# Clearing two tables in 22 small transfers from SyncE, and finishing attention sums one half of the model width at a time

## The diff under test

The five transfers of ScalarE go away. SyncE issues instead, after each of the 20 context pieces of batch 1, one part of the clearing: 15 parts of the expert table (75 rows of each of 128 partitions, so 5 rows a part, mark column and all as zeros), then, once all 15 have landed, the two sum tables, and 5 parts that write the marks (4 bytes each) over the zeros.

In attention the loop over the width's halves `d` becomes the outer one in `weighted_sum`, so that half 0 is finished before half 1 starts in each step; TensorE waits for `acc` half by half. VectorE scales half 0 ahead of `turn_over`, subtracts it and scales half 1 behind it, and subtracts half 1 where it subtracted both before, in the next step.

```diff
@@ -212,6 +212,8 @@
     return sum(PIECE_LOADS[k % 2:k + 1:2])
 
 
+ROW_PARTS, MARK_PARTS = 15, PIECES - 15
+assert SP_ % ROW_PARTS == 0 and CAP % MARK_PARTS == 0
 PIECE_AT = {0: {}, 1: {}}
 for _k in range(PIECES):
     PIECE_AT[0].setdefault(15 + _k // 2, []).append(_k)
@@ -379,7 +381,7 @@
         s_split, s_chi = sem("s_split"), sem("s_chi")
         s_pads, s_seen = sem("s_pads"), sem("s_seen")
 
-        s_z, s_zero = sem("s_z"), sem("s_zero")
+        s_z, s_zero, s_mark = sem("s_z"), sem("s_zero"), sem("s_mark")
         s_xin = [sem("s_xin0"), sem("s_xin1")]
         s_res, s_gw, s_fw, s_xnt = sem("s_res"), sem("s_gw"), sem("s_fw"), sem("s_xnt")
 
@@ -476,7 +478,30 @@
             sp.dma_start(gate_w[:], gate_t.rearrange("(c p) e -> p c e", p=128)).then_inc(s_gw, 16)
             for j in range(2):
                 sp.dma_start(x1_pair[0:S, j], x[j]).then_inc(s_xin[j], 16)
-            context(1)
+
+            def zero_part(k):
+
+                if k < ROW_PARTS:
+                    part = slice(k * SP_ // ROW_PARTS, (k + 1) * SP_ // ROW_PARTS)
+                    sp.dma_start(xn_rows[0:DUMP].rearrange("(p r) d -> p r d", p=128)[:, part],
+                                 row[:, 0:1].to_broadcast([128, SP_ // ROW_PARTS, RW])).then_inc(s_zero, 16)
+                else:
+                    part = slice((k - ROW_PARTS) * CAP // MARK_PARTS, (k - ROW_PARTS + 1) * CAP // MARK_PARTS)
+                    sp.dma_start(xn_rows[0:DUMP, D:D + 1].rearrange("(p r) d -> p (r d)", p=E)[:, part], empty[:, part].bitcast(F32),
+                                 allow_slow_non_contiguous=True).then_inc(s_mark, 16)
+
+            def zero_sums(n):
+                sp.dma_start(moe_sum[n].rearrange("(p r) d -> p r d", p=SUMP),
+                             row[0:SUMP, 0:1, 0:D].to_broadcast([SUMP, (NTOK + CAP) // SUMP, D])).then_inc(s_zero, 16)
+
+            sp.wait_ge(s_z, 2)
+            for k in range(PIECES):
+                context(1, [k])
+                if k == ROW_PARTS:
+                    sp.wait_ge(s_zero, 16 * ROW_PARTS)
+                    for n in range(2):
+                        zero_sums(n)
+                zero_part(k)
             with sp.Fori(1, PAIRS) as i:
                 for j in range(2):
                     context(2 * i + j)
@@ -723,17 +748,11 @@
                     sc.wait_ge(s_nmx, b + 1)
                     nc.scalar.activation(ex[0:S], logit_ps[0:S], ACT.Exp, bias=nmx[0:S], scale=1.0, accum_out=esum[0:S]).then_inc(s_ex, 1)
 
-            def zero_tables():
-
-                sc.wait_ge(s_z, 2)
-                groups = xn_rows[0:DUMP].rearrange("(p r) d -> p r d", p=128)
-                sc.dma_start(groups[:, :, 0:D], row[:, 0:1, 0:D].to_broadcast([128, SP_, D])).then_inc(s_zero, 16)
-                sc.dma_start(groups[:, :, D + 1:RW], row[:, 0:1, 0:E].to_broadcast([128, SP_, E])).then_inc(s_zero, 16)
-                sc.dma_start(xn_rows[0:DUMP, D:D + 1].rearrange("(p r) d -> p (r d)", p=E), empty.bitcast(F32),
-                             allow_slow_non_contiguous=True).then_inc(s_zero, 16)
-                for n in range(2):
-                    sc.dma_start(moe_sum[n].rearrange("(p r) d -> p r d", p=SUMP),
-                                 row[0:SUMP, 0:1, 0:D].to_broadcast([SUMP, (NTOK + CAP) // SUMP, D])).then_inc(s_zero, 16)
+            def weighted_high(i, j, g, c):
+
+                w = group_width(g)
+                sc.wait_ge(s_uscale, (2 * i + j) * NG * DC + g * DC + c + 1)
+                nc.scalar.activation(ut_hi[:, c, g * 256:g * 256 + w], acc[:, c, 0:w], ACT.Copy).then_inc(s_uhi, 1)
 
             def probs_high(i, s):
 
@@ -769,15 +788,10 @@
                         fill_hi(f)
                     for at, a in events_at(s, first):
                         if a in PV and PV[a][3] == KC:
-                            j, g, _, _ = PV[a]
-                            w = group_width(g)
                             for c in range(DC):
-                                sc.wait_ge(s_uscale, (i + at) * 2 * NG * DC + (j * NG + g) * DC + c + 1)
-                                nc.scalar.activation(ut_hi[:, c, g * 256:g * 256 + w], acc[:, c, 0:w], ACT.Copy).then_inc(s_uhi, 1)
+                                weighted_high(i + at, *PV[a][0:2], c)
                     if s < STEPS:
                         probs_high(i, s)
-                    if first and s == 2:
-                        zero_tables()
                     for at, a in events_at(s, first):
                         if a - 1 in Y_STEP:
                             j = Y_STEP[a - 1]
@@ -939,7 +953,8 @@
                 if stage_no == 0:
 
                     if isinstance(b, int) and b == 0:
-                        dve.wait_ge(s_zero, 80)
+                        dve.wait_ge(s_zero, 16 * (ROW_PARTS + 2))
+                        dve.wait_ge(s_mark, 16 * MARK_PARTS)
                         dve.wait_ge(s_const, 7)
                     after(s_yfree, b + 2)
                     link(nc.vector.bn_stats(stats[0:S, 0], x1_pair[0:S, j]))
@@ -1039,22 +1054,20 @@
                 dve.wait_ge(s_inv, n + 1)
                 nc.vector.transpose(inv_t[:, 0:m], row_inv[:, 0:m].unsqueeze(2).to_broadcast([128, m, QB])).then_inc(s_invt, 1)
 
-            def scaled(i, j, g):
+            def scaled(i, j, g, c):
 
                 n, w = (2 * i + j) * NG + g, group_width(g)
                 dve.wait_ge(s_invt, n + 1)
-                for c in range(DC):
-                    dve.wait_ge(s_accfull, n * DC + c + 1)
-                    nc.vector.tensor_tensor(acc[:, c, 0:w], acc[:, c, 0:w], inv_t[:].rearrange("p k q -> p (k q)")[:, 0:w],
-                                            ALU.mult).then_inc(s_uscale, 1)
-
-            def weighted_low(i, j, g):
+                dve.wait_ge(s_accfull, n * DC + c + 1)
+                nc.vector.tensor_tensor(acc[:, c, 0:w], acc[:, c, 0:w], inv_t[:].rearrange("p k q -> p (k q)")[:, 0:w],
+                                        ALU.mult).then_inc(s_uscale, 1)
+
+            def weighted_low(i, j, g, c):
 
                 n, w = (2 * i + j) * NG + g, group_width(g)
-                for c in range(DC):
-                    dve.wait_ge(s_uhi, n * DC + c + 1)
-                    cols = slice(g * 256, g * 256 + w)
-                    nc.vector.tensor_tensor(ut_lo[:, c, cols], acc[:, c, 0:w], ut_hi[:, c, cols], ALU.subtract).then_inc(s_accfree, 1)
+                dve.wait_ge(s_uhi, n * DC + c + 1)
+                cols = slice(g * 256, g * 256 + w)
+                nc.vector.tensor_tensor(ut_lo[:, c, cols], acc[:, c, 0:w], ut_hi[:, c, cols], ALU.subtract).then_inc(s_accfree, 1)
 
             def turn_over(i, s):
 
@@ -1079,7 +1092,7 @@
                         largest_half(i, s, 0)
                     for at, a in events_at(s, first):
                         if a in UT_LOW:
-                            weighted_low(i + at, *UT_LOW[a])
+                            weighted_low(i + at, *UT_LOW[a], 1)
                     if s < STEPS:
                         if tile_subs(s) > 2:
                             largest_half(i, s, 1)
@@ -1093,11 +1106,15 @@
                     for at, a in events_at(s, first):
                         if a in SUM_AT:
                             sums(i + at, *SUM_AT[a])
+                    for at, a in events_at(s, first):
+                        if a in PV and PV[a][3] == KC:
+                            scaled(i + at, *PV[a][0:2], 0)
                     if s < STEPS:
                         turn_over(i, s)
                     for at, a in events_at(s, first):
                         if a in PV and PV[a][3] == KC:
-                            scaled(i + at, *PV[a][0:2])
+                            weighted_low(i + at, *PV[a][0:2], 0)
+                            scaled(i + at, *PV[a][0:2], 1)
                     for f in fills[1:2]:
                         fill_lo(f)
                     for at, a in events_at(s, first):
@@ -1328,12 +1345,13 @@
                     w = group_width(g)
                     if c0 == 0:
 
-                        pe.wait_ge(s_accfree, i * 2 * NG * DC + (j * NG + g) * DC + 1)
                         pe.wait_ge(s_plo, i * STEPS + j * TILES + GROUPS[g][-1] + 1)
                         if g == 0:
                             pe.wait_ge(s_split, (2 * i + j + 1) * PIECES)
-                    for c in range(c0, c1):
-                        for d in range(DC):
+                    for d in range(DC):
+                        if c0 == 0 and not (isinstance(i, int) and i == j == g == d == 0):
+                            pe.wait_ge(s_accfree, i * 2 * NG * DC + (j * NG + g) * DC + d)
+                        for c in range(c0, c1):
                             cols = slice(d * 128, (d + 1) * 128)
                             ins = products(acc[:, d, 0:w], [(c_hi[:, j, c, cols], c_lo[:, j, c, cols],
                                                              pt_hi[g % 2][:, c, 0:w], pt_lo[g % 2][:, c, 0:w])],
```

## The program it belongs to

```python
x = x + tanh(g_xattn[0]) * xattn(layernorm(x), ctx)          # x 8x100x256, ctx 8x1444x256
    q = (x @ Wq) * 128**-0.5; k = ctx @ Wk; v = ctx @ Wv     # 16 heads of 128
    attn = softmax(q @ k.T); return (attn @ v) @ Wo
x = x + tanh(g_ffn[0]) * moe(layernorm(x))
    topk_w, topk_idx = top_k(softmax(x @ gate_w.T), 6)       # weights scaled to sum 1
    buf[e, pos] += x[token]    where pos < C = 150           # 64 experts, 150 slots each
    eo = (silu(buf @ w_gate.T) * (buf @ w_up.T)) @ w_down.T
    y[token] += eo[e, pos] * weight
    return y + shared_swiglu(x)
```

## Baseline

| | before |
|---|---|
| median of the timed runs | 1489.51 us |
| profiled execution, time / span | 1485.09 / 1483.5 us |
| mean granted TensorE clock, share of full speed | 0.944 |
| TensorE / VectorE / ScalarE / GpSimd busy | 1265.1 / 979.8 / 652.2 / 763.0 us |

### Its profile

The page is one execution under the profiler, slowest core; times in us unless marked ns, Lnnn a source line. Parts: engine busy times, 40 slices in busy tenths (PEclk is TensorE's granted clock), DMA queues, the critical chain, the costliest instruction groups (busy, mean ns, idle before and its releaser), DMA issues.

```text
span 1483.5 us, 44394 instructions
## 1 busy us (share of the span) xinstructions
PE 1265.1 (85%) x17040; PEld 954.7 (64%) x17040; DVE 979.8 (66%) x2468; ACT 652.2 (44%) x1652; POOL 763.0 (51%) x637
## 2 busy tenths in 40 slices
PE   7530599999899899989989998998997989999992
PEld 6320477787676677757657776766775766666661
DVE  5320477778767868876776887678678357666661
ACT  4210355435334444533443453344244237776771
POOL 3420245455355566535556653556433428787783
PEclk9865799999999999999999999999999999999996
DMA  6489601111010121101012110101100359999984
GB/s 210 119 233 134 59 19 33 36 31 34 17 41 22 32 61 32 33 18 41 23 36 56 34 36 12 43 22 47 42 27 1 98 139 198 227 222 221 219 200 89
DMA packets 134114, 118.66 MB, mean 80 GB/s; under 512 B 46894, under 2 KB 123922, under 8 KB 133922
## 3 DMA queue, kind: packets, MB, share of 16 engines
q1 hardware_dynamic: 86587, 84.22, 20.5%
q10 hardware_dynamic: 31638, 15.09, 7.4%
q0 software_dynamic: 15696, 16.74, 6.8%
HBM read 83.35 MB, written 32.62 MB: 78 GB/s over the span
## 4 chain that ended last, share of the span: by engine, by line
PE 32%; DVE 25%; DMA 12%; issue 12%; ACTq 5%; SPq 5%; ACT 4%; POOL 4%; DVEq 1%; POOLq 0%
PE ps L1225 19%; PE ps L1323 11%; DMA moe_sum<-eo,xe 7%; DVE ps L1006 6%; DVE pt L1065 3%; ACT probs L766 2%; ACTq L731 2%; DVE neg_max L1021 2%; ACTq L732 2%; DMA wd<-in_ed_t 2%; DVE ps L1048 2%; DVE ut_lo L1057 2%; DVE row_inv L1037 2%; DMA raw<-in_ctx_cols 2%; POOL pt_lo L592 1%
## 5 line engine op out<-in xcount | busy, mean ns | idle before, releaser
L592 POOL TENSOR_TENSOR pt_lo<-pt,pt_hi 128x1536 bf16<-128x1536 f32 (+1 forms) x104 | 311.3, 2994 | 426.7 <-ACT pt_hi L746 422.3
L1225 PE MATMUL ps<-pt_hi,c_hi 128*128 128x256 f16 (+1 forms) x1152 | 323.8, 281 | 47.4 <-DVE ut_lo L1057 47.4
L1225 PE MATMUL ps<-pt_lo,c_hi 128*128 128x256 bf16 (+1 forms) x1152 | 323.1, 280 | 0.0
L1225 PE MATMUL ps<-pt_hi,c_lo 128*128 128x256 f16 (+1 forms) x1152 | 322.8, 280 | 0.0
L766 ACT ACTIVATE probs<-ps,neg_max 128x361 f32<-128x361 f32 x400 | 219.2, 561 | 220.3 <-DVE neg_max L1021 220.3
L1323 PE MATMUL ps<-ct_hi,q_hi 128*32 128x361 f16 x3200 | 264.5, 320 | 13.7 <-ACT probs L766 10.0
L1323 PE MATMUL ps<-ct_lo,q_hi 128*32 128x361 bf16 x3200 | 263.6, 319 | 0.0
L1323 PE MATMUL ps<-ct_hi,q_lo 128*32 128x361 f16 x3200 | 263.4, 318 | 0.0
L1065 DVE STREAM_TRANSPOSE pt<-probs 128x1536 f32<-128x1536 f32 (+1 forms) x104 | 176.7, 1700 | 127.0 <-POOL pt_lo L592 74.8
L746 ACT ACTIVATE pt_hi<-pt 128x1536 f16<-128x1536 f32 (+1 forms) x104 | 148.8, 1430 | 186.1 <-DVE pt L1065 186.1
L677 POOL DMA_INDIRECT moe_sum<-eo,xe x128 | 196.6, 1536 | 65.7 <-issue 31.9
(11 more groups left out here) (173 smaller groups left out, 2604.1 us busy)
## 6 DMA issues: line engine op xcount, KB each, us to landing
wgu<-in_egu_t SPq DMA_DIRECT2D x64, 352.0 KB
raw<-in_ctx_rows SPq DMA_DIRECT2D x376, 32.0 KB, 1.7
raw<-in_ctx_cols SPq DMA_DIRECT2D x64, 180.5 KB, 2.3
xe<-xn_rows SPq DMA_DIRECT2D x64, 150.6 KB
xn_rows<-row ACTq DMA_DIRECT2D x1, 9600.0 KB
wd<-in_ed_t SPq DMA_DIRECT2D x64, 88.0 KB
wd<-in_ed_t SPq DMA_DIRECT2D x64, 64.0 KB
xn_rows<-row ACTq DMA_DIRECT2D x1, 2400.0 KB
```

What stands on the lines that cost most here:

```text
L592: nc.gpsimd.tensor_tensor(pt_lo[g % 2][:, :, off:off + m], pt[:, :, 0:m], pt_hi[g % 2][:, :, off:off + m], ALU.subtract).then_inc(s_plo, 1)
L1225: ins = nc.tensor.matmul(dst, l, r, start=first and n == 0, stop=last and n == len(steps) - 1)
```

## A guess before measuring

The prediction took TensorE to bound the attention stage wherever nothing holds it up. Clearing 69 us plus sums 28 us made 97 us, so 1489.5 - 97 = 1392 us, range 1368 to 1420.

## Timing with the edit

The kernel now needs 4.6% less time.

The changed kernel takes 1423.65 us (median of 9 runs, 1416.63 to 1428.1) against 1489.97 us of the kernel before beside it; the ratio is 0.9541, with a 95% interval of 0.9507 to 0.9574. That is 66 us less, where 97 were forecast; the time lies 3.65 us above the forecast range.

What follows compares the result with a forecast made beforehand.

Steps and rivals of the forecast that it cites:

- ScalarE's transfers are the stall: Attention stage: ScalarE issues three transfers from 84.26 to 164 us; TensorE waits 74.3 us for its next activation's split.
- 74 less 5: Clearing moved off ScalarE: 74 us gained, 5 taken off for context pieces that arrive late behind a part.
- the clearing fits between the context pieces: SyncE's queue in batch 1: about 110 us left for clearing that took the other queue at most 80 us.
- the 28 us for the sums: Attention sums: most of TensorE's 26 waits for the last subtraction from `acc`, 36.2 us, vanish; 28 us counted.
- strongest way to end slower: Parts delay context pieces, 74 us return; scaling makes scores wait 0.7 us in 48 groups: about 1523 us; slower 0.03.
- the 69 us of the clearing: Gain booked for taking the clearing's transfer issues off ScalarE onto SyncE's queue: 69 us.

## Afterwards

### Why the forecast of 1392 us missed: one gain arrived, the other only changed its name

**The main cause.** Nearly all of the 66 us comes from the clearing. With the clearing alone moved to SyncE, and the sums as before, the kernel went from 1500.31 to 1432.40 us on one chip, 67.9 us; the changed sums added 6.0 us there. With the sums alone changed, and the clearing as before, the time was 0.9993 of the kernel before (0.9958 to 1.0027).

**The forecast that ScalarE's transfers are the stall was right.** ScalarE stood in the issue of its last four transfers from 84 to 164 us (the forecast called them three, as one row holds two), and no other engine had work left after about 92 us. With the transfers on SyncE's queue TensorE is busy for all of 80 to 160 us, and the first attention output comes at 232.69 us instead of 299.70, 67 us earlier, where 74 less 5 were forecast.

**The forecast that the clearing fits between the context pieces was right for the table and wrong for the rest.** The 15 parts cost nothing that TensorE's rows show. The two sum tables and the marks, put ahead of the seventeenth context piece, held GpSimd for 17.04 us and TensorE for 8.2 us. With the sum tables beside earlier pieces and the marks behind the last one, that wait was gone and the first output came at 224.35 us.

**The step that failed is the 28 us for the sums.** The forecast took a wait of TensorE, for the last subtraction from `acc`, as time that comes back when the wait goes, and put no price on what VectorE and ScalarE do later for it. The wait did go: from 34.9 to 7.1 us between the first and the seventh output. But the scores of a later step need the exponentials, and those need VectorE's reductions and turn-over, which come no earlier: VectorE's queue holds the same work in either order, and in the steps with routing and row sums it runs nearly without gaps, 11.94 us of work in the 13 us from 664 to 677 us of the changed kernel. In the 8 us ahead of each of TensorE's 18 waits of over 0.4 us for the exponentials VectorE was busy for 0.84 to 0.93 of the time, against 0.77 over the stretch. So the wait for the exponentials rose from 9.7 to 33.2 us, TensorE's idle time fell by 4.1 us only, and the stretch shrank from 768.6 to 767.4 us. In place of 28 us the sums brought 4.1 us there, and 6.0 us in the timed runs on one chip. The Trainium skill, on its page "PSUM — Partial Sum Buffer" (section "Engine vs sequencer instructions"), says that VectorE's queue is strictly first in, first out; the trace agrees in those 13 us, where the instructions start in the program's order, with 1.73 us of turn-over only behind 1.03 us of spreading the row sums.

**A smaller part of the shortfall lies behind attention, where the forecast expected no change.** The profile of the changed kernel has its eighth output 69.5 us earlier, but takes 321.0 us from there to the end, against 309.1 us before. The rows show TensorE's clock at 0.50 for some 20 us of it, and at 1.00 at that place before. Of the eleven profiles of this kernel and its variants the two without the drop take 308.3 and 309.1 us from the eighth output on, the nine with it 316.8 to 326.4 us. An estimate from these figures: without the drop the profiled execution would have taken about 1415 us (1427.34 less 11.9), inside the forecast range, and the 28 us of the sums would be missing all the same. How many of the timed runs have the drop is not known.

**That it is VectorE's work, and not its order,** shows in two trials. Scaling half 0 behind the turn-over again, as before the change, gave 20.1 us of waits for `acc` and 22.2 us for the exponentials, 42.3 together, against 40.3 with the change and 44.6 before it; on one chip its median was 6.6 us lower, none of them between the outputs. Taking the row sums out of later batches took 83.8 us off VectorE's busy time in that stretch and 44.2 us off the stretch (10.5 of them busy time of TensorE, at a granted clock of 1.00 instead of 0.98), and then the changed sums saved 12.7 us of TensorE's idle time (31.1 to 18.5) instead of 4.1. Even then it was not 28: with VectorE relieved the kernel before waited only 18.6 us for `acc`.

**The forecast's strongest way to end slower**, context pieces held back and scores delayed by the scaling, did happen in part: 8.2 us of waiting at one piece, and the waits that came back at the exponentials. Together they stayed far below the 67 us.

**Its range was too narrow** for a sum of two gains of which one hung on the next limit: its upper end, 1420 us, is about the 1489.5 us of the kernel before less the 69 us of the clearing, so nothing was left for a second shortfall. The profile before showed that limit: TensorE already waited for the exponentials ten times, 9.7 us, in the same stretch.

What stays open is whether turning over first is faster at all. Its median was 6.6 us lower, but the four runs of each overlap, their granted clock was higher (0.960 to 0.965 against 0.955 to 0.960), and the profiles show equal attention stretches. Open is also which share of the held-up context piece is due to the sum tables and which to the marks, as both were moved together.

### What to carry to other kernels

An engine that computes should not issue transfers that hold it, as ScalarE was held here for 79 us; give them in parts to a queue whose engine has nothing else to do, and put no long or slow part ahead of a load that someone waits for. Before a wait is booked as a gain, ask which engine released it and what that engine has to do next: if its queue is full in the same steps, the wait moves to its next product. A short trial that leaves out some of that engine's work can show it.

### What the runs showed of the hardware that was not expected

A transfer's issue can be almost free or hold its engine for tens of microseconds: the first of ScalarE's five transfers, of 9600 rows of 1024 bytes, was issued in 0.69 us, and the next, of as many rows of 256 bytes, stood for 31.84 us, while the rows show 280 GB/s from 92 to 116 us. The same table in 15 parts took about 0.43 us of issue for most of them, 1.31 us at most.

The four-byte marks move slowly: from 148 to 156 us of the kernel before the rows show 4 GB/s at a DMA share of 1.86, against 287 GB/s at 1.10 in the stretch of 1024-byte rows (the last two columns). That the window holds the marks is read from their place in ScalarE's queue, behind the two parts of the table, and from their 37.5 KB, which 4 GB/s would move in about 9 us, an estimate.

```profile
92.00:100.00 8.00, 0.00 (x0) 0.00 (x0) 0.00 (x0) 0.00 (x0) 0.00 (x0) 0.57 1.10 287
148.00:156.00 8.00, 0.00 (x0) 0.00 (x0) 0.00 (x0) 0.00 (x0) 0.00 (x0) 0.50 1.86 4
```

The Trainium skill's page "DMA: Bandwidth & Descriptors" (section "Specifications") puts the smallest transfer for the full rate at 512 bytes and says that smaller ones are read, modified and written; these rows agree as far as the rate goes.

TensorE's clock fell to its lower level, 1.2 GHz (0.50 in the rows), for some 20 us behind the eighth output of the changed kernel, after TensorE had waited 3.3 us for a sum of VectorE's, which itself stood 7.0 us for the stored attention rows to be read back; in the profile of the kernel before TensorE waited 2.1 us at that place, and the clock stayed at 1.00. Of the eleven profiles of this kernel and its variants nine show the drop, behind waits of 2.3 to 3.3 us there; the other one without it, of the changed kernel with the marks written last, waited 1.6 us. The first row is the kernel before, the others the changed one:

```profile
1208.40:1218.40 10.00, 8.81 (x84) 6.62 (x83) 6.48 (x17) 5.09 (x15) 0.00 (x0) 1.00 0.28 65
1133.00:1143.00 10.00, 10.00 (x25) 6.75 (x24) 3.19 (x8) 0.00 (x0) 0.00 (x0) 0.50 0.55 133
1143.00:1153.00 10.00, 9.42 (x28) 6.11 (x27) 1.92 (x4) 0.42 (x1) 0.00 (x0) 0.50 0.00 0
```

That is why the two spans differ by only 57.6 us, where the outputs came 67 to 70 us earlier. The change is not needed for it: the kernel before without most row sums, with its old clearing and old order, shows the clock at 0.50 at the same place. That the longer wait is the cause is not shown.
